# Attention on one core: the next head's key loads stand three steps earlier among the DMA transposes

## The chip, the core and the metric

The kernel runs on one core of one Trainium2 chip. The metric is the time of one execution on the device, in microseconds (us), and less is better. Matrix products run on TensorE (PE; PEld is its weight load), elementwise work on VectorE (DVE), ScalarE (ACT) and GpSimd (POOL). SyncE (SP) computes nothing: it holds a list of waits and DMA issues and goes through it strictly in order.

## The reference

One block of a network over an image with 512 channels and 64 x 64 places, so 4096 tokens: attention with four heads of width 128 and a relative position bias, added to the input, and then a layer that sends each token through one of eight 512 x 512 matrices. The part that matters here:

```python
qkv = jnp.einsum('oc,bchw->bohw', w_qkv, fmap)
q, k, v = jnp.split(qkv, 3, axis=1)
q, k, v = map(to_heads, (q, k, v))            # 4 heads, 4096 tokens, width 128
q = q * SCALE
sim = jnp.einsum('bhid,bhjd->bhij', q, k)     # 4096 x 4096 for each head
sim = sim + rel_pos_bias(q, rel_height, rel_width)
attn = jax.nn.softmax(sim, axis=-1)
out = jnp.einsum('bhij,bhjd->bhid', attn, v)
...
x = x + _L0_conv_ref(_ln_c(x), L0_conv_w_qkv, L0_conv_rel_height, L0_conv_rel_width)
t = t + _L0_ffn_ref(_ln_t(t), L0_ffn_W)
```

## The kernel before

The kernel has three stages one after another: `project` (layer norm, q, k, v and bias products, written to HBM as pairs of half-precision tensors, a high and a low part), `attend` (the attention, from about 365 us to 1856 us of the span), and `bin_experts` (the last layer).

The change is in `attend`. It works through 64 blocks of 256 queries (`QB`), 16 blocks (`NBQ`) to a head. A block has 8 steps (`STEPS`): two tiles of 128 queries (t) by four chunks of 1024 keys (c), so step s is t = s // 4, c = s % 4. Here "step 15.4" means block 15, step 4. The blocks are written out one after another in Python (L622 and L681), so each engine's list is one fixed sequence. Pieces of a step:

- PE `score` (L739): six matrix products of a query tile with a key chunk, into one of three PSUM pairs. It waits for the key chunk (`k_loaded`, L746, at the start of a head in effect), and for `low` of the step seven before it (L748). It signals `scored`.
- DVE `bias` (L879): adds the position bias that POOL made (L713) and finds the row maximum.
- ACT `exponent` (L824) and `high` (L836), which stand five steps behind `score` in the code: the exponential, and its rounding to half precision into the buffer `r_both[c]`. There is one such buffer per chunk, so `high` of a step waits until the transpose of the step four before it has landed (`turned`, L840).
- DVE `low` (L897): the remainder of that rounding into the same buffer, six steps behind `score`; it signals `lo_done`.
- SP `turn` (L650): waits for `hi_done` and `lo_done` of its step and issues one DMA transpose (L657) of `r_both[c]` into `p_both`, where the weights lie transposed.
- PE `weigh` (L759): 13 steps behind `score`, products of the transposed weights with the values. At an even step it waits for the transposes of both query tiles of a chunk (`turned`, L765), so `weigh` at step n.0 needs `turn` of step n.4.

A head's keys lie in one buffer, `k_sb`, of four chunks of 512 KB, with no second buffer: the next head's chunk c may be loaded only when the last block of the head has scored that chunk for its second tile, at step 4 + c. `next_k` (L661) does that, in blocks 15, 31 and 47 only: it waits for `scored` of step n.(4 + c) and issues the load (L75). The values have the same arrangement (`next_v`, L668, L638), in blocks 16, 32 and 48. Twice in four blocks, in odd blocks, SP also issues the store and load of two tiles (L648, L644), four bias loads (L90, L94) and a load of queries (L80). All of this and the 512 transposes stand in SP's one list, in the order of L681 to L703.

Before the change the load of chunk c stands directly ahead of the transpose of step n.c, c = 0 to 3, of the same last block.

Of the kernel before, what the change touches and what calls it, by code (L numbers as in the profile page):

```python
# [28 lines left out]
CPT = T // CH  # L29
# [43 lines left out]
def load_k_chunk(sp, k_dram, k_sb, h, c, loaded):  # L73
    keys = slice(c * CH, (c + 1) * CH)
    sp.dma_start(k_sb[:, :, keys], k_dram[h, :, :, keys]).then_inc(loaded, 16)  # L75


def load_q(sp, q_dram, q_sb, group, loaded):
    h, b = divmod(group, NB)
    sp.dma_start(q_sb[:, :, :], q_dram[h, :, :, b * B:(b + 1) * B]).then_inc(loaded, 16)  # L80


def load_bias_group(sp, rel_dram, lw, lh, group, loaded):
    h, b = divmod(group, NB)
    for xx in range(P // SIDE):
        own = slice(xx * SIDE, (xx + 1) * SIDE)
        src = rel_dram[h, b * B:(b + 1) * B, :].rearrange("(k x y) r -> x y k r", x=P // SIDE, y=SIDE)[xx]

        by_column = bass.AP(src.tensor, src.offset + (SIDE - 1), [[REL - 1, SIDE], [P * REL, TPB], [1, SIDE]])
        sp.dma_start(lw[own, :, :], by_column).then_inc(loaded, 16)  # L90

        by_row = bass.AP(src.tensor, src.offset + (P + SIDE - 1 - xx) - b * (B // SIDE),
                         [[REL, SIDE], [P * REL - P // SIDE, TPB], [1, SIDE]])
        sp.dma_start(lh[own, :, :], by_row).then_inc(loaded, 16)  # L94
# [433 lines left out]
def attend(nc, sem, q_dram, k_dram, v_dram, rel_dram, x_t, h1_dram, stats, first, mv, ident, scales, k_sb, q_sb,  # L528
# [4 lines left out]
    STEPS = TPQ * CPT  # L533
# [7 lines left out]
    BY_DMA = JPC - 1  # L541
    TAIL_LAG = 8
    PAIRS_PER_BLOCK = STEPS // 2
    FIRST_LAG, FIRST_STEP = 3, 3

    with ExitStack() as ctx:
# [54 lines left out]
        def weights_of(like, s):  # L601

            return pair_ps[(like * STEPS + s + CPT) % PAIRS]
# [21 lines left out]
        with nc.Block() as block:  # L625

            @block.sync
            def _(sp):

                sp.sem_inc(biased, BEHIND)  # L630

                def place(dram, group):
                    h, b = divmod(group, NB)
                    return dram[b * B:(b + 1) * B, h * DH:(h + 1) * DH].rearrange("(k p) d -> p k d", p=P)

                def load_v(h, c):
                    own = slice(c * 2 * CH, (c + 1) * 2 * CH)
                    sp.dma_start(v_sb[:, own], v_dram[h, :, own]).then_inc(v_loaded[c], 16)  # L638

                def load_bias(group):  # L640
                    load_bias_group(sp, rel_dram, lw[group % RINGS], lh[group % RINGS], group, bias_loaded[group % RINGS])

                def load_x(group):
                    sp.dma_start(x_own[:, :, :], place(x_t, group)).then_inc(x_loaded, 16)  # L644

                def store_out(group):
                    sp.wait_ge(o_done, PER_GROUP * (group + 1))
                    sp.dma_start(place(h1_dram, group), o_out[:, :, :]).then_inc(stored, 16)  # L648

                def turn(n, s):  # L650
                    t, c = divmod(s, CPT)
                    own = slice(t * P, (t + 1) * P)
                    if t == 0 and n >= 2:
                        sp.wait_ge(weighed, (n - 2) * STEPS + 2 * (c + 1))
                    sp.wait_ge(hi_done, n * STEPS + s + 1)
                    sp.wait_ge(lo_done, n * STEPS + s + 1)
                    sp.dma_start_transpose(p_both[n % 2][c][:, :, :, own].rearrange("p j s q -> p (j s) q"),  # L657
                                           r_both[c][:, 0:BY_DMA, :, :].rearrange("p j s k -> p (j s k)")) \
                      .then_inc(turned[c], 16)

                def next_k(n, c):  # L661

                    h, b = divmod(n, NBQ)
                    if b == NBQ - 1 and h + 1 < HEADS:
                        sp.wait_ge(scored, n * STEPS + (TPQ - 1) * CPT + c + 1)
                        load_k_chunk(sp, k_dram, k_sb, h + 1, c, k_loaded[c])

                def next_v(n, c):  # L668

                    h, b = divmod(n, NBQ)  # L670
                    if b == 0 and 0 < h < HEADS:
                        sp.wait_ge(weighed, (n - 1) * STEPS + 2 * (c + 1))
                        load_v(h, c)

                load_k_chunk(sp, k_dram, k_sb, 0, CPT - 1, k_loaded[CPT - 1])
                load_bias(1)
                load_q(sp, q_dram, q_sb[1], 1, q_loaded[1])
                for c in range(CPT):
                    load_v(0, c)
                load_x(0)  # L680
                for n in range(NBLK + 2):  # L681
                    next_k(n, 0)
                    for s in range(STEPS):
                        if n < NBLK:
                            turn(n, s)
                        if 0 <= s < CPT - 1:
                            next_k(n, s + 1)
                        if s % 2 == 1:
                            next_v(n, s // 2)
                        last = n % PER_GROUP == PER_GROUP - 1  # L690
                        group = n // PER_GROUP
                        if s == 2 and last and group >= 1:
                            store_out(group - 1)
                            if group < GROUPS:
                                load_x(group)
                        if s == 3 and last and group + 2 < GROUPS:
                            sp.wait_ge(biased, group * PER_GROUP * STEPS + BEHIND)
                            load_bias(group + 2)
                        if s == 4 and last and group + 2 < GROUPS:
                            sp.wait_ge(scored, group * PER_GROUP * STEPS)  # L700
                            ring = (group + 2) % RINGS
                            load_q(sp, q_dram, q_sb[ring], group + 2, q_loaded[ring])
                sp.wait_ge(stored, GROUPS * 16)  # L703
# [34 lines left out]
            def _(pe):  # L738
# [20 lines left out]
                def weigh(n, like, s):  # L759
# [3 lines left out]
                    if s % 2 == 0:  # L763
                        pe.wait_ge(v_loaded[c], 16 * (n // NBQ + 1))
                        pe.wait_ge(turned[c], 16 * TPQ * (n + 1))  # L765
                        pe.wait_ge(tail_copied, n * PAIRS_PER_BLOCK + CPT // 2 + c // 2 + 1)
                    for i in range(TILES_PER_STEP):
# [8 lines left out]
                def turn_tails(n, like, s):  # L776

                    pe.wait_ge(lo_done, n * STEPS + s + 2)
                    if like >= 1 or s >= 2:
                        pe.wait_ge(tail_copied, n * PAIRS_PER_BLOCK + s // 2)  # L780
                    if s == TURN_STEP + 1 and like >= 1:
# [9 lines left out]
                def turn_out(n, like):  # L791
                    pe.wait_ge(o_copied, n + 1)
                    if like < NBLK - 1:
                        pe.wait_ge(tail_copied, (n + 1) * PAIRS_PER_BLOCK + TURN_STEP // 2 + 1)
                    else:
                        pe.wait_ge(tail_copied, (n + 1) * PAIRS_PER_BLOCK)
                    if like >= 1:
# [23 lines left out]
            def _(act):  # L821
# [14 lines left out]
                def high(n, like, s):  # L836
                    t, c = divmod(s, CPT)
                    act.wait_ge(exp_done, n * STEPS + s + 1)
                    if t or like:
                        act.wait_ge(turned[c], 16 * (n * TPQ + t))  # L840
                        act.wait_ge(tail_turned, n * PAIRS_PER_BLOCK + (s - CPT) // 2 + 1)
                    act.activation(r_both[c][:, :, 0, :], weights_of(like, s)[:, :].rearrange("p (j k) -> p j k", k=P),  # L842
                                   ACT.Copy, scale=2.0 ** P_UP).then_inc(hi_done, 1)

                def copy_tails(n, like, s):

                    t, c = divmod(s, CPT)
                    own = slice(t * P, (t + 1) * P)
                    act.wait_ge(tail_turned, n * PAIRS_PER_BLOCK + s // 2 + 1)
                    if t == 0 and like >= 2:  # L850
# [556 lines left out]
```

## Time and profile before

| | us |
|---|---|
| median of 3 runs | 2058.21 (2058.19 to 2062.74) |
| profiled execution, whole | 2063.11 |
| its span in the trace | 2061.3 |
| PE busy in the span | 1903.4 (92%) |
| DVE busy | 1612.0 (78%) |
| ACT busy | 1483.7 (72%) |
| POOL busy | 1091.7 (53%) |
| DMA transposes a_p<-a_r | 512 |
| key loads k<-k_halves | 16, of them 12 in `next_k` |

SP has no busy time in the profile, because all of its instructions are waits and issues; its issues are seen in the timeline as rows of SPq, with the time that each issue held SP. A key load is an issue of SPq at L75, a transpose one at L657. The time from an issue to its landing is a separate figure of the same view.

### The profile page before, as it was taken

The page shows a single profiled execution, that of the slowest core. Times are in us where ns is not written, and L with a number is a line of the kernel's source. Part 1 is how long each engine was busy: PE and PEld are TensorE (multiplying, and loading weights), DVE is VectorE, ACT ScalarE, POOL GpSimd, SP SyncE. Part 2 cuts the span into 40 slices and gives each one's busy share as a digit, 9 for nine tenths or more (in the row PEclk, how much of TensorE's full clock was granted, in tenths as well). Part 3 has the DMA queues.
Part 4 walks back from the last instruction along what each step waited for, and adds up shares of the span by engine and source line. Part 5 has one row for each costly group of instructions (what it writes and reads, how often), then busy time and mean ns, then how long its engine had stood idle before and what let it go on. Part 6 is the DMA issues. An engine that isn't in the chain of part 4 may idle for free. (4 is left out here: it accounts for less than half of the span.)

```text
span 2061.3 us, 37590 instructions
## 1 busy us (share of the span) xinstructions
PE 1903.4 (92%) x12708; PEld 1353.1 (66%) x12709; DVE 1612.0 (78%) x2737; ACT 1483.7 (72%) x2084; POOL 1091.7 (53%) x675
## 2 busy tenths in 40 slices
PE   4999999799999989999998999999899999981997
PEld 3777777366666655666665566666566666661776
DVE  5443442799999978999998899999889999977664
ACT  3333333698999978989998799999889999973111
POOL 1000000866666655766666566666566666624454
PEclk9999999899999999999999999999999999995999
DMA  4445545899999999999999999999999999996343
GB/s 154 151 137 160 166 148 164 177 181 192 188 187 188 192 213 187 191 182 194 187 187 218 200 184 185 189 189 191 211 211 187 186 187 190 188 169 189 112 144 97
DMA packets 1090341, 368.70 MB, mean 179 GB/s; under 512 B 979070, under 2 KB 1069694, under 8 KB 1090176
## 3 DMA queue, kind: packets, MB, share of 16 engines
q1 hardware_dynamic: 1083776, 347.65, 85.5%
q0 software_dynamic: 6400, 18.92, 2.9%
q8 instruction: 94, 1.54, 0.3%
q14 instruction: 71, 0.58, 0.1%
HBM read 72.84 MB, written 60.85 MB: 65 GB/s over the span
## 5 line engine op out<-in xcount | busy, mean ns | idle before, releaser
L713 POOL TENSOR_TENSOR a_pos<-bias_by_column,bias_by_row 128x1024 f32<-128x1024 f32 x512 | 973.0, 1901 | 812.0 <-DVE a_tops L884 453.0
L900 DVE SCALAR_TENSOR_TENSOR a_r<-a_pair,a_r 128x1024 f16<-128x1024 f32 x512 | 624.5, 1220 | 94.2 <-ACT a_r L842 86.6
L884 DVE CUSTOM_DVE_ANT_0 a_rows<-a_pair,a_pos 128x1024 f32<-128x1024 f32 x512 | 624.9, 1220 | 49.7 <-PE a_pair L69 32.9
L832 ACT ACTIVATE a_pair<-a_rows,a_neg_top,scales 128x1024 f32<-128x1024 f32 x512 | 619.4, 1210 | 46.0 <-DVE a_tops L884 45.6
L842 ACT ACTIVATE a_r<-a_pair 128x1024 f16<-128x1024 f32 x512 | 522.6, 1021 | 49.3 <-issue 23.1
L67 PE MATMUL a_o<-a_p,a_v 128*128 128x256 f16 x1792 | 489.1, 273 | 35.7 <-DMA a_p<-a_r 35.6
L69 PE MATMUL a_o<-a_p,a_v 128*128 128x256 f16 x1792 | 489.3, 273 | 0.0
L68 PE MATMUL a_o<-a_p,a_v 128*128 128x256 f16 x1792 | 489.3, 273 | 0.0
L67 PE MATMUL a_pair<-k,q 128*128 128x512 f16 x1024 | 391.3, 382 | 27.9 <-DVE a_r L900 11.2
L68 PE MATMUL a_pair<-k,q 128*128 128x512 f16 x1024 | 391.1, 382 | 0.0
L69 PE MATMUL a_pair<-k,q 128*128 128x512 f16 x1024 | 390.9, 382 | 0.0
L67 PEld LDWEIGHTS a_o<-a_p,a_v 128*128 128x128 f16 x1792 | 175.4, 98 | 79.6 <-issue 42.6
L436 DVE SCALAR_TENSOR_TENSOR p_out<-p_bank,scales,p_out 128x512 f16<-128x512 f32 x96 | 72.0, 750 | 193.8 <-ACT p_out L359 193.8
L359 ACT ACTIVATE p_out<-p_bank,scales 128x512 f16<-128x512 f32 x96 | 66.0, 688 | 186.9 <-PE p_bank L69 186.9
L68 PEld LDWEIGHTS a_o<-a_p,a_v 128*128 128x128 f16 x1792 | 175.4, 98 | 37.3
L852 ACT ACTIVATE a_p_tail<-a_turn 128x512 f16<-128x512 f16 x256 | 152.0, 594 | 63.5 <-PE a_turn L787 52.4
L69 PEld LDWEIGHTS a_o<-a_p,a_v 128*128 128x128 f16 x1792 | 175.6, 98 | 20.6
L69 PEld LDWEIGHTS a_pair<-k,q 128*128 128x128 f16 x1024 | 100.8, 98 | 122.8 <-issue 3.5
L67 PEld LDWEIGHTS a_pair<-k,q 128*128 128x128 f16 x1024 | 100.6, 98 | 106.1 <-issue 16.1
L68 PEld LDWEIGHTS a_pair<-k,q 128*128 128x128 f16 x1024 | 100.8, 98 | 67.8 <-issue 1.9
L787 PEld LDWEIGHTS a_turn<-a_ident_half,a_r 128*128 128x128 f16 x1024 | 79.1, 98 | 64.2 <-DVE a_r L900 3.8
L1173 ACT ACTIVATE f_xfhi<-f_turn 128x512 fp32r<-128x512 f32 x40 | 24.0, 599 | 124.1 <-PE f_turn L1131 124.1
(154 smaller groups left out, 2371.3 us busy)
## 6 DMA issues: line engine op xcount, KB each, us to landing
rel_products<-p_rel SPq DMA_DIRECT2D x32, 512.0 KB, 3.1
p_x<-x_t SPq DMA_DIRECT2D x8, 1024.0 KB, 5.8
q_halves<-p_out SPq DMA_DIRECT2D x32, 256.0 KB, 2.6
k_halves<-p_out SPq DMA_DIRECT2D x32, 256.0 KB, 2.6
v_halves<-p_out SPq DMA_DIRECT2D x32, 256.0 KB, 2.3
q<-q_halves SPq DMA_DIRECT2D x32, 256.0 KB, 3.9
k<-k_halves SPq DMA_DIRECT2D x16, 512.0 KB, 5.1
a_v<-v_halves SPq DMA_DIRECT2D x16, 512.0 KB, 5.0
```

Source lines behind the costliest of these rows:

```text
L67: pe.matmul(out, w_lo, m_hi, start=first, stop=False)
L68: pe.matmul(out, w_hi, m_lo, start=False, stop=False)
L69: return pe.matmul(out, w_hi, m_hi, start=False, stop=last)
L359: act.activation(half_of(idx, 0), whole_of(idx), ACT.Copy, scale=scale_of(idx)).then_inc(hi_done, 1)
L436: dve.scalar_tensor_tensor(out=half_of(idx, 1), in0=whole_of(idx), scalar=scale_of(idx), in1=half_of(idx, 0), op0=ALU.mult, op1=ALU.subtra ...
L713: pool.tensor_tensor(pos[c][:, :].rearrange("p (x y) -> p x y", y=SIDE), lw[own][:, k, :].unsqueeze(1).to_broadcast([P, CH // SIDE, SIDE]) ...
L787: mm = pe.transpose(tail_ps[:, k * P:(k + 1) * P], r_both[c + i][:, BY_DMA, half, :], ident_half[:, :])
L832: act.activation(weights_of(like, s)[:, :], rows[s][:, :], ACT.Exp, bias=neg_top[:, t:t + 1], scale=scales[:, TRUE_LOGITS:TRUE_LOGITS + 1] ...
L842: act.activation(r_both[c][:, :, 0, :], weights_of(like, s)[:, :].rearrange("p (j k) -> p j k", k=P), ACT.Copy, scale=2.0 ** P_UP).then_in ...
L852: act.activation(p_tail[like % 2][:, c:c + 2, :, own].rearrange("p c s q -> p (c s) q"), tail_ps[:, :].rearrange("p (x q) -> p x q", q=P), ...
L884: dve.tensor_tensor_reduce(rows[s][:, :], score_of(like, s)[:, :], pos[c][:, :], 1.0, -3.0e38, ALU.add, ALU.max, tops[:, t, c:c + 1]) \
L900: dve.scalar_tensor_tensor(out=r_both[c][:, :, 1, :], in0=weights_of(like, s)[:, :].rearrange("p (j k) -> p j k", k=P), scalar=2.0 ** P_UP ...
```

## The change

`K_EARLY = 3` steps are added. In `attend`'s list of SP each key load is put three steps ahead of where it stood. With the old order the load of chunk 0 stood ahead of `turn` of step n.0 of the head's last block, now it stands ahead of step 5 of the block before; chunk 1 ahead of step 6, chunk 2 ahead of step 7, and chunk 3 ahead of step n.0. The waits themselves (`scored` of step n.(4 + c)) and the number of instructions are the same, and no other engine's list changes.

```diff
@@ -541,6 +541,7 @@
     BY_DMA = JPC - 1
     TAIL_LAG = 8
     PAIRS_PER_BLOCK = STEPS // 2
+    K_EARLY = 3
     FIRST_LAG, FIRST_STEP = 3, 3
 
     with ExitStack() as ctx:
@@ -679,12 +680,12 @@
                     load_v(0, c)
                 load_x(0)
                 for n in range(NBLK + 2):
-                    next_k(n, 0)
                     for s in range(STEPS):
+                        ahead, c = divmod(s + K_EARLY, STEPS)
+                        if c < CPT:
+                            next_k(n + ahead, c)
                         if n < NBLK:
                             turn(n, s)
-                        if 0 <= s < CPT - 1:
-                            next_k(n, s + 1)
                         if s % 2 == 1:
                             next_v(n, s // 2)
                         last = n % PER_GROUP == PER_GROUP - 1
```

## Rows read from the trace of the kernel before

**Rows 1.** Busy time by window around blocks 15 and 16; first line names the columns.

```profile
core 0: us, PE busy (x) PEld busy (x) DVE busy (x) ACT busy (x) POOL busy (x), PEclk, DMA share, GB/s
691.00:714.00 23.00, 23.00 (x172) 15.99 (x170) 20.90 (x35) 20.98 (x31) 15.06 (x10) 1.00 1.12 200
714.00:737.00 23.00, 20.32 (x146) 13.10 (x145) 18.59 (x31) 18.31 (x27) 13.84 (x9) 1.00 1.11 231
```

**Rows 2.** Waits (waiting <- waited for: us, times, longest), and one from PE's timeline.

```profile
PEld a_pair L67 <- DMA k<-k_halves: 10.1, 8, 2.4
...
PE a_pair L67 <- DMA k<-k_halves: 7.9, 8, 2.1
...
726.93 0.39 PE L67 MATMUL a_pair<-k,q 128*128 128x512 f16 x1 [1.17 <-DMA k<-k_halves]
```

**Rows 3.** PE's timeline: start, duration, instruction, idle before it and its releaser.

```profile
791.11 0.27 PE L67 MATMUL a_o<-a_p,a_v 128*128 128x256 f16 x1 [2.39 <-DMA a_p<-a_r]
...
1533.42 0.37 PE L67 MATMUL a_o<-a_p,a_v 128*128 128x256 f16 x1 [3.09 <-DMA a_p<-a_r]
```

**Rows 4.** SP's timeline, `turn` 14.4 to 14.7: start, time that SP was held.

```profile
704.13 2.18 SPq L657 DMA_TRANSPOSE a_p<-a_r  x1
...
706.95 2.90 SPq L657 DMA_TRANSPOSE a_p<-a_r  x1
...
709.94 1.56 SPq L657 DMA_TRANSPOSE a_p<-a_r  x1
...
712.38 1.73 SPq L657 DMA_TRANSPOSE a_p<-a_r  x1
```

**Rows 5.** SP on: chunk 0, `turn` 15.0, 15.3, 17.4, 18.0 and 18.1.

```profile
714.16 1.02 SPq L75 DMA_DIRECT2D k<-k_halves  x1
715.29 2.37 SPq L657 DMA_TRANSPOSE a_p<-a_r  x1
...
727.72 3.98 SPq L657 DMA_TRANSPOSE a_p<-a_r  x1
...
786.84 1.58 SPq L657 DMA_TRANSPOSE a_p<-a_r  x1
...
795.64 2.10 SPq L657 DMA_TRANSPOSE a_p<-a_r  x1
...
798.67 1.58 SPq L657 DMA_TRANSPOSE a_p<-a_r  x1
```

**Rows 6.** Timelines: last products of scores 15.4, 31.4, 47.4; `low` 14.5; `high` 15.2.

```profile
708.90 0.38 PE L69 MATMUL a_pair<-k,q 128*128 128x512 f16 x1
...
1081.21 0.38 PE L69 MATMUL a_pair<-k,q 128*128 128x512 f16 x1
...
1452.46 0.38 PE L69 MATMUL a_pair<-k,q 128*128 128x512 f16 x1
...
705.65 1.23 DVE L900 SCALAR_TENSOR_TENSOR a_r<-a_pair,a_r 128x1024 f16<-128x1024 f32 x1 [0.40 <-ACT a_r L842]
...
717.95 1.02 ACT L842 ACTIVATE a_r<-a_pair 128x1024 f16<-128x1024 f32 x1
```

**Rows 7.** SP's timeline: `turn` 30.5 to 30.7 together; `turn` 46.5, 46.6, 46.7.

```profile
1081.11 5.88 SPq L657 DMA_TRANSPOSE a_p<-a_r  x3
...
1451.47 1.57 SPq L657 DMA_TRANSPOSE a_p<-a_r  x1
...
1453.29 1.90 SPq L657 DMA_TRANSPOSE a_p<-a_r  x1
...
1455.95 1.54 SPq L657 DMA_TRANSPOSE a_p<-a_r  x1
```

**Rows 8.** All 512 transposes: time that SP was held (ns), who waited, time to landing.

```profile
L657 SPq DMA_TRANSPOSE a_p<-a_r x512: 1295/1954/5034, 380.0 to 1846.8; - x171
...
  PE a_o L67: 35.6, 32
...
DMA to landing us min/median/max: 3.9/4.6/7.4
```

## The prediction

> **What bounds the kernel now.** The chain of work that ended last covers the last stage only, so it says nothing of the attention, where the change lies. I read the windows first, then who waited for whom, then the timelines of PE and SP side by side. Away from the places where a head ends, PE is busy all of the time (23.00 of 23 us just ahead of the first of them), with a granted clock of 1.00 and the DMA engines counted above 1 [rows 1]. As soon as the next head's keys are loaded, PE falls to 20.32 of 23 us at the same clock, while the DMA traffic rises from 200 to 231 GB/s [rows 1]. So only the stretches after the three head changes have anything to give; everywhere else PE is the bound and does not meet the change.
>
> Two kinds of idle stand on PE in those stretches. One is named after the key load: 7.9 us in 8 waits on PE, 10.1 us by its weight loads, the longest of the first head change 1.17 us at 726.93 [rows 2]. This is the wait that an earlier load can remove. The other is named after the transposes: 35.6 us in 32 waits in all [rows 8], among them 2.39 us at 791.11 after the first head change and 3.09 us at 1533.42 after the third [rows 3]. It comes later than the first kind, and the question is whether what is won at the keys is simply waited for again at the transposes.
>
> SP answers it. Up to 14.7 SP goes from one transpose to the next with gaps, that is, it waits for `low`: 14.5 starts 706.95 - (705.65 + 1.23) = 0.07 us after its `low` has ended [rows 4, 6]. From the load of chunk 0 at 714.16 SP's rows follow each other with 0.05 to 0.1 us between them (0.43 us once, ahead of 15.6) for 83.6 us, to 795.64 + 2.10 = 797.74; the next start, 798.67, is the first behind a real gap [rows 5]. In that stretch stand 25 transposes, four key and four value loads, two stores and two loads of tiles, eight bias loads and two of queries. A transpose holds SP for 1.95 us as the median and up to 5.03 [rows 8]; 15.3 took 3.98, behind its group's extra traffic [rows 5]. So SP, not any compute engine, sets the pace for 83.6 us. The waits that the profile ascribes to SP in this stretch name ACT's and PE's later signals, which fall inside long issues; the starts, back to back, are the evidence that it waited for none of them. The stretch acts on the end of the kernel in one place: PE's `weigh` 17.0 needs `turn` 17.4, issued at 786.84 [rows 5], and starts at 791.11 after the idle [rows 3]. After that PE is saturated again. The other two head changes have the same shape.
>
> **What the change does to SP's list, part by part.** It removes and adds no instruction. It moves 12 issues, four at each of three head changes, and with each its wait for `scored`. What counts is when SP's back-to-back stretch begins and how much lies in it, because its end at 17.4 is what PE waits for.
>
> First head change. With the new order chunk 0 stands ahead of `turn` 14.5. SP is through with 14.4 at 704.13 + 2.18 = 706.31 [rows 4], but chunk 0 may go only when score 15.4 has ended, at 708.90 + 0.38 = 709.28 [rows 6]. SP therefore stands still for 2.97 us, while `low` 14.5 is done at 706.88. Queued behind it on SP are `turn` 14.5 and everything after it. From 709.3 on I expect no further stop: chunk 1 stands behind an issue of chunk 0 (1.02 us) and a transpose of at least 1.6 us, so it is reached at 712 or later, about when score 15.5 ends, which is one step of PE (about 2.8 us) later than 15.4; chunks 2 and 3 are reached later still, with some slack. Before the change the same part of the list had gaps of its own: 706.95 - 706.31 = 0.64, 709.94 - 709.85 = 0.09 and 712.38 - 711.50 = 0.88 us [rows 4]; beyond the 0.1 us that every pair of issues has, they come to 1.3. Everything from 15.3 on has exactly the same issues ahead of it as before. It thus comes later by 2.9 - 1.3 = 1.6 us, if each issue holds SP as long as it did.
>
> Second. SP is through with 30.4 some 0.1 us ahead of the start of 30.5, at 1081.01 [rows 7]; score 31.4 ends at 1081.21 + 0.38 = 1081.59 [rows 6]. SP stops for 0.5 us. The three transposes that stood there took 5.88 us together, close to three medians, without gaps to be used up [rows 7, 8]. Later by 0.5 us.
>
> Third. SP is free at 1451.37, score 47.4 ends at 1452.46 + 0.38 = 1452.84 [rows 6, 7], so it stops for 1.4 us. Of the old gaps, 0.25 ahead of 46.6 and 0.76 ahead of 46.7 [rows 7], some 0.8 us are used up. Later by 0.6 us.
>
> Sum: 1.6 + 0.5 + 0.6 = 2.7 us later at the three `turn`s that PE waits for, and the end of the kernel with them. On the other side stand the waits for keys. With chunk 0 issued at about 709.3 instead of 714.16 it lands some 5 us sooner, and all of PE's 7.9 us at the keys should go. I cost that gain at nothing, because what hides it is SP's stretch: PE arrives earlier at the transposes of blocks 15 to 17 and waits longer there. If that cover were not there, the whole of it, up to 10.1 us, would show.
>
> The transposes that are moved back also have readers: 14.5 is issued near 710.4 instead of 706.95, 14.6 near 714 instead of 709.94, 14.7 near 718 instead of 712.38, 15.0 near 721 instead of 715.29. The first reader of 14.6 is `high` 15.2, which started at 717.95 [rows 6]. With a landing 3.9 to 7.4 us after the issue, 4.6 as the median [rows 8], 714 + 4.6 = 718.6, or 720 to 721 under load. So ACT should wait here by 1 to 3 us, in about the place where PE waited for the keys. I put that at nothing as well, for the same reason: `low` 15.2 then ends near 723 at the latest, and SP gets to that transpose only at about 726.
>
> A median transpose holds SP for 1.95 us and lands 4.6 us after its start [rows 8], so issuing is some 40% of it. The Trainium skill (DMA: Bandwidth & Descriptors, section Issuing engines are not separate DMA queues) says that the time a sequencer spends on starting a DMA is usually small beside the DMA itself; by that SP's order would be nearly free, the 2.7 us would vanish, and the trace does not agree.
>
> **How it stands to the runs.** The sum is made on an execution of 2063.11 us, 4.9 us above the median. It is a difference of a few stops of one engine and should hold for either. 2058.2 + 2.7 = 2060.9 us, or +0.13%.
>
> **The rivals.** (a) The waits for keys are real and are gained. If the issue times of the transposes in the stretch are long only because the key loads stand among them (15.3 took 3.98 us with all of that in flight, 15.0 only 2.37 [rows 5]), then spreading the loads to an earlier place shortens the stretch, and PE keeps what it wins: 7.9 to 10.1 us [rows 2], 2048 to 2050. For it speaks that the DMA engines move 200 GB/s before and 231 in the stretch [rows 1], so there was some room ahead. Against it speaks that the stretch reaches 60 us past the last key load, and that in the window ahead the DMA share was already above 1. The Trainium skill (the same page, section Rules for kernel authors) advises to issue a DMA early and to wait for it late, which is this outcome.
>
> (b) Slower. The delay of the transposes is not absorbed. It acts in the loop `low` n.s, `turn` n.s, `high` of four steps later, `low` of that step: each of 14.5 to 15.0 is 3.5 to 5.5 us later, and behind it ACT and then SP itself are late. It decides from the point where `low` 15.1 or 15.2 ends after SP has reached it, so that SP stops again within the stretch. By the times above the margin is about 3 us. If it is used up, each head change costs the 2 to 3 us of ACT's wait on top of the shift: 3 x 2.5 + 2.7 = 10 us, 2068.
>
> (c) The change does not do what it says: the earlier place has no effect because the wait for `scored` holds the loads where they were. The scores end at 709.28, against an issue at 714.16, so this needs PE to be about 5 us later, which nothing here does. It would give 2058.
>
> **How the numbers follow.** The forecast, a shift of 1 to 4 us: 0.69. Rival (a), whole or by more than half: 0.13. Rival (b): 0.12. Rival (c) or a smaller part of (a): 0.06. A measurement of this kernel can tell about 0.3% (6.2 us) from no change, so the limits are 2052.0 and 2064.4. Faster has rival (a) but for a small part: 0.12. Slower has rival (b) and the upper edge of the forecast, since the three runs and the profiled one already spread by 4.9 us: 0.13. The rest, 0.75, is no change. The range that should hold 8 in 10 reaches from 2051, just above (a), to 2067, just below (b).
>
> **What would show it.** Right, if in the changed trace the key loads are issued near 709.3, 712.5, 717 and 721, SP shows a gap of about 3 us ahead of the first, PE's waits on the key loads are gone, the waits of PE and ACT on the transposes have grown by about as much, and the 15.3 and 17.4 transposes start 1 to 3 us later relative to score 15.4. If the back-to-back stretch is shorter than 83.6 us plus the three transposes by several us, rival (a) is at work. If SP shows gaps of more than 0.5 us between 15.0 and 17.4, it is (b). The prediction is wrong at its root if the time that a transpose holds SP depends on what lies around it so much that the sum of the same issues is not the same.

## The result, and the profile after

The change makes the kernel slightly slower: a median of 2066.1 us in 15 runs (2062.73 to 2071.38) against 2061.08 us in 15 runs of the kernel before (2057.51 to 2063.36). The ratio is 1.0028, with a 95% interval of 1.002 to 1.0035, so 4 to 7 us more. The forecast was +2.7 us, with a range of 2051 to 2067.

The list of waits of the changed kernel, for PE (waiting, waited for, total, times, longest). It answers to [rows 2] and [rows 8]:

```profile
PE a_o L67 <- DMA a_p<-a_r: 37.8, 30, 3.4
...
PE a_pair L67 <- DVE a_r L901: 18.7, 15, 4.3
```

The line of PE on the key loads, 7.9 us before, is not in the list any more. PE's wait on `low` (DVE a_r) stands there with 18.7 us, where it had 11.2 before. The time PE waited for keys is now time it waits for `low`, which waits for `high`, which waits for a transpose. PE's own timeline shows the new name at the first two scores that it had waited for, and a longer wait for a transpose at a `weigh` behind them (last column: idle before, and what ended it):

```profile
724.64 0.38 PE L67 MATMUL a_pair<-k,q 128*128 128x512 f16 x1 [0.78 <-DVE a_r L901]
729.38 0.38 PE L67 MATMUL a_pair<-k,q 128*128 128x512 f16 x1 [1.76 <-DVE a_r L901]
739.53 0.27 PE L67 MATMUL a_o<-a_p,a_v 128*128 128x256 f16 x1 [2.86 <-DMA a_p<-a_r]
```

SP's timeline of the changed kernel from `turn` 14.4 on (start, time that SP was held); it answers to [rows 4, 5]:

```profile
702.82 2.53 SPq L658 DMA_TRANSPOSE a_p<-a_r  x1
707.96 0.57 SPq L75 DMA_DIRECT2D k<-k_halves  x1
708.62 3.26 SPq L658 DMA_TRANSPOSE a_p<-a_r  x1
711.94 0.58 SPq L75 DMA_DIRECT2D k<-k_halves  x1
712.61 3.17 SPq L658 DMA_TRANSPOSE a_p<-a_r  x1
715.84 0.59 SPq L75 DMA_DIRECT2D k<-k_halves  x1
716.52 2.34 SPq L658 DMA_TRANSPOSE a_p<-a_r  x1
718.91 0.83 SPq L75 DMA_DIRECT2D k<-k_halves  x1
719.85 8.58 SPq L658 DMA_TRANSPOSE a_p<-a_r  x3
728.48 0.58 SPq L649 DMA_DIRECT2D h<-a_o_out  x1
729.12 0.49 SPq L645 DMA_DIRECT2D a_x_own<-x_t  x1
729.71 2.82 SPq L658 DMA_TRANSPOSE a_p<-a_r  x1
...
786.66 1.63 SPq L658 DMA_TRANSPOSE a_p<-a_r  x1
```

The scores 15.4 and 31.4 of the changed kernel end 0.38 us behind these two starts of PE, at 707.93 and 1081.97:

```profile
707.55 0.38 PE L69 MATMUL a_pair<-k,q 128*128 128x512 f16 x1
...
1081.59 0.38 PE L69 MATMUL a_pair<-k,q 128*128 128x512 f16 x1
```

SP is through with 14.4 at 705.35 and stands still until 707.96, right behind the score's end: a stop of 2.61 us. From there it goes back to back. Two rows compare what follows. `turn` 15.3 starts 729.71 - 707.93 = 21.78 us after score 15.4 has ended, before it was 727.72 - 709.28 = 18.44. `turn` 17.4, for which PE waits, starts 786.66 - 707.93 = 78.73 us after it, before 77.56. So 3.3 us were lost up to 15.3, and 2.2 of them came back on the way to 17.4.

The last place to look at is PE's restart. First the windows of the changed kernel (PEclk is the third number from the right), which answer to [rows 1], then its timeline:

```profile
714.00:737.00 23.00, 19.59 (x139) 12.55 (x136) 17.61 (x30) 17.52 (x25) 12.91 (x9) 1.00 1.06 223
783.00:806.00 23.00, 18.85 (x121) 12.13 (x120) 16.11 (x30) 15.52 (x23) 11.54 (x7) 0.85 0.93 176
```

```profile
790.96 0.37 PE L67 MATMUL a_o<-a_p,a_v 128*128 128x256 f16 x1 [2.42 <-DMA a_p<-a_r]
791.13 0.42 PE L68 MATMUL a_o<-a_p,a_v 128*128 128x256 f16 x1
...
793.47 0.63 PE L67 MATMUL a_pair<-k,q 128*128 128x512 f16 x1
```

The same in the kernel before, from its windows and timeline; its first row of `weigh` 17.0 stands in [rows 3]:

```profile
783.00:806.00 23.00, 18.89 (x125) 12.03 (x124) 16.89 (x31) 16.41 (x24) 12.13 (x8) 0.93 1.01 185
```

```profile
791.76 0.27 PE L67 MATMUL a_o<-a_p,a_v 128*128 128x256 f16 x1
...
792.69 0.63 PE L67 MATMUL a_pair<-k,q 128*128 128x512 f16 x1
```

The granted clock over 783 to 806 is 0.85 against 0.93. The products of `weigh` 17.0 run at the lower of the two levels (1.2 GHz) from the first one on in the changed kernel, in the kernel before only from about the tenth on. They take 793.47 - 790.96 = 2.51 us against 792.69 - 791.11 = 1.58. That is another 0.9 us, on the path that sets the end, and it is not won back: the next score ends 5.28 us after the restart against 4.35 before.

### The profile page after: what moved, and what is told of

Its sections match the earlier page's. It is cut to its first block and busy times, and to the rows that moved or that the text cites. A ratio compares the mean times of both kernels' runs of the same rounds, so it can differ in the third digit from the quotient of the medians.

```text
span 2063.8 us, 37590 instructions
## 1 busy us (share of the span) xinstructions
PE 1908.2 (92%) x12708; PEld 1357.1 (66%) x12709; DVE 1612.1 (78%) x2737; ACT 1483.9 (72%) x2084; POOL 1092.4 (53%) x675
## 2 busy tenths in 40 slices
DMA packets 1090341, 368.70 MB, mean 179 GB/s; under 512 B 979070, under 2 KB 1069694, under 8 KB 1090176
## 5 line engine op out<-in xcount | busy, mean ns | idle before, releaser
L67 PE MATMUL a_pair<-k,q 128*128 128x512 f16 x1024 | 391.7, 383 | 24.3 <-DVE a_r L901 18.7
```

The costliest lines, as they stand in the source:

```text
L67: pe.matmul(out, w_lo, m_hi, start=first, stop=False)
```

## The experiments

All ratios are to runs of the kernel before on the same chip at the same time; the runs were made in several groups on different chips, so two of them are compared by their ratios and not by their times. The last column of the table is a reading of the traces by one measure: the time from the end of score n.4 of a head's last block to the landing of `turn` (n + 2).4, the transpose that PE waits for, summed over the three head changes. It is 243.2 us in the kernel before (81.6 for the first). Each trace is one execution, so this column has no interval.

| kernel | ratio, 95% interval | us against before | three head changes, trace |
|---|---|---|---|
| the change | 1.0028 (1.002 to 1.0035) | +5.8 | +4.3 |
| one step ahead | 0.999 (0.9979 to 1.0001) | -2 | -0.1 |
| two steps ahead | 1.001 (1.0 to 1.0021) | +2 | -0.5 |
| four steps ahead | 1.0097 (1.0079 to 1.0115) | +20 | +22.3 |
| spare buffers, no waits | 1.0005 (0.9994 to 1.0017) | +1 | -1.2 |
| the waits alone | 1.0039 (1.0025 to 1.0053) | +8 | +8.8 |
| no key loads | 0.9934 (0.9918 to 0.995) | -14 | -16.9 |
| no key loads, waits | 0.9933 (0.9912 to 0.9954) | -14 | -11.6 |
| small loads, no waits | 0.9931 (0.991 to 0.9953) | -14 | -13.1 |
| loads by ACT | 1.0041 (1.0027 to 1.0055) | +8 | +11.1 |
| loads by POOL | 1.0064 (1.0039 to 1.0089) | +13 | +9.3 |
| second key buffer | 0.9949 (0.9934 to 0.9965) | -11 | -16.9 |
| and half of the values | 0.9926 (0.991 to 0.9941) | -15 | -26.0 |

**Is it SP's stop?** Two theories: S, the cost is that SP stops for the score with transposes queued behind it; T, the cost is that transposes lie behind key loads, wherever SP stops.

```diff
-    K_EARLY = 3
+    K_EARLY = 2
```

> K_EARLY = 2 instead of 3: chunk 0 stands ahead of transpose 14.6. Theory S (SP's stop for the score is the cost): in the trace of before SP was through with 14.5 at 709.85 and score 15.4 ended at 709.28, so there is no stop, and the time is that of before, a difference of -1 to +2 us. Theory T (the cost is that four transposes lie behind four key loads, wherever SP stops): three transposes still do, so about three quarters of the 5 us that the change costs stay, +3.5 to +4.5 us. Both expect PE's waits on the key loads to be gone or under 1 us.

Measured: a ratio of 1.001 (1.0 to 1.0021), about 2 us, and no wait of PE on a key load that counts. SP's rows at the first head change show no gap of more than 0.2 us ahead of the first load. This is the upper edge of what S expected, and below T's 3.5; the interval (0 to 4.3 us) reaches into both, so this run alone does not decide between them.

```diff
-    K_EARLY = 3
+    K_EARLY = 4
```

> K_EARLY = 4 instead of 3: chunk 0 stands ahead of transpose 14.4. Theory S: SP stops from the end of 14.3 to the end of score 15.4, some 5.2 us instead of 2.6, at each of three head changes, so 7 to 8 us more than the change, +12 to +14 us against before. Theory T: nothing more lies behind the loads than a fifth transpose, +1 us over the change, +6 us against before.

Measured: 1.0097 (1.0079 to 1.0115), 20 us more. S has the sign and T is out by far, but S, too, was short. SP's timeline of this kernel says why:

```profile
700.85 2.02 SPq L658 DMA_TRANSPOSE a_p<-a_r  x1
708.44 0.57 SPq L75 DMA_DIRECT2D k<-k_halves  x1
709.10 2.38 SPq L658 DMA_TRANSPOSE a_p<-a_r  x1
711.53 0.91 SPq L75 DMA_DIRECT2D k<-k_halves  x1
712.53 3.13 SPq L658 DMA_TRANSPOSE a_p<-a_r  x1
719.33 0.55 SPq L75 DMA_DIRECT2D k<-k_halves  x1
```

There is the expected stop (5.57 us ahead of 708.44) and a second one of 3.7 us, from 715.66 to 719.33, which the expectation did not have. Chunk 2 waits for score 15.6. PE reaches that only after `weigh` 14.0, and `weigh` 14.0 needs the very transpose, 14.4, that SP had held back:

```profile
714.92 0.37 PE L67 MATMUL a_o<-a_p,a_v 128*128 128x256 f16 x1 [3.47 <-DMA a_p<-a_r]
```

So with one more step the delay goes once around through PE and comes back to SP.

**The same order without the stop.**

```diff
-    sp.wait_ge(scored, n * STEPS + (TPQ - 1) * CPT + c + 1)
-    load_k_chunk(sp, k_dram, k_sb, h + 1, c, k_loaded[c])
+    sp.wait_ge(k_spare_loaded[c % 2], 16 * (2 * h + c // 2))
+    sp.dma_start(k_spare[c % 2][:, :, :], k_dram[h + 1, :, :, c * CH:(c + 1) * CH]) \
+      .then_inc(k_spare_loaded[c % 2], 16)
```

PE's wait for the keys of a later head is left out with it, here and in the other three runs without such keys.

> The order of the change, but the 12 key loads go to two spare buffers and wait for no score (all heads are scored with the first head's keys, so the output is not that of the reference). SP's list has the same issues of the same size in the same places and no stop. Theory S: the stretch begins at the end of transpose 14.4 and the old gaps are used up: 1 to 2 us earlier at each head change than before, -2 to -5 us against before. Theory T: as the change, +5 us.

Measured: 1.0005 (0.9994 to 1.0017), where the change has 1.0028. The intervals do not meet: with the same DMAs in the same places, taking the wait away takes the loss away. T is wrong as the whole cause. But the gain of 2 to 5 us that S expected did not come. SP's rows (L660 the transposes, L669 the loads to the spare buffers):

```profile
704.50 1.65 SPq L660 DMA_TRANSPOSE a_p<-a_r  x1
706.20 1.34 SPq L669 DMA_DIRECT2D a_k_spare<-k_halves  x1
707.63 3.37 SPq L660 DMA_TRANSPOSE a_p<-a_r  x1
711.05 0.59 SPq L669 DMA_DIRECT2D a_k_spare<-k_halves  x1
711.73 3.05 SPq L660 DMA_TRANSPOSE a_p<-a_r  x1
```

Transposes 14.6 and 14.7 had held SP for 1.56 and 1.73 us [rows 4]; next to the key loads 14.5 to 14.7 hold it for 2.3 to 3.4. The room that the old gaps seemed to offer was in part not there.

This run is also the test of rival (a): no score waits for a key load in it, no stop is paid for, and it is not faster than the kernel before. While SP's loaded stretch stands behind them, PE's 7.9 us at the keys are worth nothing.

**The waits without the loads behind them.** The kernel before, its loads in their old places, and the change's waits alone in the new ones:

```diff
+                        ahead, c = divmod(s + 3, STEPS)
+                        if c < CPT:
+                            await_score(n + ahead, c)
                         if n < NBLK:
                             turn(n, s)
```

`await_score` waits for the score as the change does, and issues nothing.

> The kernel before, with its key loads in their old places, and the change's waits for the scores alone, in the new places (ahead of transposes 14.5, 14.6, 14.7 and 15.0). SP stops as in the change, 1.5 to 2.6 us at a head change, and then has only light transposes until the old place of chunk 0. Theory S (the stop shifts the loaded stretch): 0.5 to 2 us a head change, +2 to +5 us against before. If the stop costs only when key loads follow it at once, as the run with waits and no loads suggests: 0 to +1 us. PE's waits on the key loads stay at 6 to 8 us.

Measured: 1.0039 (1.0025 to 1.0053), 8 us: more than S expected, and the alternative of 0 to 1 us is out. The rows of `turn` 14.4 to 14.7, and of chunk 0:

```profile
705.77 2.01 SPq L657 DMA_TRANSPOSE a_p<-a_r  x1
...
711.10 1.54 SPq L657 DMA_TRANSPOSE a_p<-a_r  x1
...
713.92 1.53 SPq L657 DMA_TRANSPOSE a_p<-a_r  x1
...
716.73 1.52 SPq L657 DMA_TRANSPOSE a_p<-a_r  x1
...
718.30 1.11 SPq L75 DMA_DIRECT2D k<-k_halves  x1
```

Score 15.4 ends at 710.93 here. The old place of chunk 0 is reached at 718.30, 7.4 us later; before it was 4.9 us later. SP stops for 3.32 us ahead of 14.5, and then, with no load between them, each transpose of 1.5 us is followed by a wait of 1.28 us for the next score, one step of PE later. So SP moves in step with PE and loses the rest of several steps, not one stop. In the change the loads fill that time. The run therefore shows that waits on SP cost time with the loads in their old places, but it overstates the price of the change's one stop.

**What is a head change made of?** First without the loads, then with the waits only, then with small loads.

```diff
-                    if b == NBQ - 1 and h + 1 < HEADS:
-                        sp.wait_ge(scored, n * STEPS + (TPQ - 1) * CPT + c + 1)
-                        load_k_chunk(sp, k_dram, k_sb, h + 1, c, k_loaded[c])
+                    return
```

> The 12 key loads of the later heads and their waits are left out (all heads are scored with the first head's keys, so the output is not that of the reference). If SP's back-to-back stretch is what a head change costs, it gets shorter by four issues of 0.6 to 1.0 us and by what their traffic adds to the transposes next to them, together about 1.7 us a load: 6 to 7 us a head change, -18 to -20 us against before. If PE's waits on the key loads were what counted before, they alone go: -8 to -11 us.

Measured: 0.9934 (0.9918 to 0.995), 13.6 us: between the two expectations, 1.1 us a load.

```diff
                         sp.wait_ge(scored, n * STEPS + (TPQ - 1) * CPT + c + 1)
-                        load_k_chunk(sp, k_dram, k_sb, h + 1, c, k_loaded[c])
+                        own_wait(sp, passed)
```

> The order of the change with SP's 12 waits for a score, and no key loads (all heads are scored with the first head's keys, so the output is not that of the reference). Against the run without loads and waits (2046.6) it has SP's stop of 1.5 to 2.6 us at each head change alone. Theory S: the stop shifts the stretch as in the change, +4 to +6 us, about 2051 to 2053. If the stop costs only because key loads come behind it: +0 to +1 us.

Measured: 0.9933 (0.9912 to 0.9954). By the ratios it does not differ from the run without waits, so the second expectation is the nearer one; the traces have `turn` 17.4 landing some 5 us later in the sum of three head changes (-11.6 against -16.9). With intervals of 3 to 4 us each way the two readings are not in conflict, and this remains undecided. It is the one run whose time speaks for a stop being cheap when little is queued behind it.

```diff
-    sp.dma_start(k_spare[c % 2][:, :, :], k_dram[h + 1, :, :, c * CH:(c + 1) * CH]) \
+    sp.dma_start(k_spare[c % 2][:, :, 0:CH // 8], k_dram[h + 1, :, :, c * CH:c * CH + CH // 8]) \
```

> As the run with spare buffers and no wait, but each of the 12 loads moves an eighth of the keys (64 KB instead of 512). SP issues as many DMAs in the same places. If the slots on SP are what a head change costs, the time stays near that run, 2057 to 2061 against 2060 for before. If it is the traffic of the loads that makes the transposes hold SP longer, it comes near the run without key loads, 2047 to 2051.

Measured: 0.9931 (0.991 to 0.9953), like no loads at all, although SP issues just as many DMAs, and a small one holds it as long as a large one (0.58 to 1.29 us each at the first head change). The slots on SP are nearly free; the traffic of the loads, with which the transposes around them hold SP longer, is what costs: 14.5 to 14.7 hold it for 2.36, 1.57 and 1.35 us here, against 3.37, 3.05 and 2.29 with loads of 512 KB.

**Another queue for the loads.**

```diff
                         if late:
+                            if late[2] < CPT and late[1] % NBQ == NBQ - 1 and late[1] < NBLK - 1:
+                                more_keys(act, late[0], late[2])
                             exponent(*late)
```

`more_keys` waits for the score and issues the load of the chunk, with semaphores of its own; SP issues none of the 12.

> The 12 key loads are issued by ACT, each ahead of the exponential of step n.c, where the score that frees the chunk has already ended; SP holds no key load and no wait for a score. The keys come at nearly the time of the change. If the slots on SP count, each head change gets 2.5 to 4 us shorter, -6 to -12 us against before. If the traffic counts, nothing is gained at the transposes and ACT pays 12 issues of 0.05 to 1 us beside them: -3 to +6 us against before. Against the change it is faster by its stop in both cases.

Measured: 1.0041 (1.0027 to 1.0055), 8 us, just above the higher of the two expected ranges, and not faster than the change, which both cases had expected. The median landing time of DMAs between 700 and 740 us (issue, count, KB, us):

```profile
k<-k_halves ACTq DMA_DIRECT2D x4, 512.0 KB, 11.8
```

And two transposes of SP in the same stretch, 15.0 and 15.1:

```profile
715.70 7.25 SPq L668 DMA_TRANSPOSE a_p<-a_r  x1
...
723.04 8.34 SPq L668 DMA_TRANSPOSE a_p<-a_r  x1
```

Loads that had landed in 4.7 to 5.1 us take 11.8, and transposes that had held SP for 2.4 to 3.2 us take 7 to 8. Running side by side, both suffer, and the core's DMA engines even move less between 700 and 740 us (191 GB/s; before 216). Most of the loss is at the transposes (+11.1 us in the table), and PE still waits 7.6 us for the keys themselves, which it does not in the change.

```diff
                         if like < NBLK:
+                            if s < CPT and like % NBQ == 0 and like > 0:
+                                more_keys(pool, n - 1, s)
                             position(n, like, s)
```

> The 12 key loads are issued by POOL ahead of the bias sum of step s of the next head's first block, where the score has ended. POOL is idle for a third of each step. As with ACT: -6 to -12 us against before if the slots on SP count, -3 to +3 us if the traffic does.

Measured: 1.0064 (1.0039 to 1.0089), above both expectations: between 700 and 740 us the key loads land in 8.6 us, as the median. It is uneven, though. In its one trace the second head change is 2.1 us shorter than before, with landings of 5.2 to 7.4 us, and the third 9.4 us longer, with landings up to 17.6.

**One step ahead.** K_EARLY = 1.

> K_EARLY = 1: chunk 0 stands ahead of transpose 14.7. No stop, and keys one step sooner than before. Theory S and a stretch bound by its traffic: as before, -2 to +2 us (K_EARLY = 2 gave +0.1%). If the keys' waits counted, one step sooner wins most of them: -5 to -8 us.

Measured: 0.999 (0.9979 to 1.0001). As S and a stretch bound by its traffic have it. It says less of the keys' waits than was hoped, since 4.9 of PE's 7.9 us of them are still there in the trace. With two steps at 1.001 and three at 1.0028, the cost begins where the wait for the score becomes a stop.

**The traffic taken out of the stretch.**

```diff
+        k_odd = sb("a_k_odd", [P, 2, T], F16)
+        keys_of = [k_sb, k_odd]
...
+                    if b in K_BLOCKS and h + 1 < HEADS:
+                        c = K_BLOCKS.index(b)
+                        sp.wait_ge(scored, h * NBQ * STEPS)
+                        sp.wait_ge(k_loaded[c], 16 * (h + 1))
+                        load_k_chunk(sp, k_dram, keys_of[(h + 1) % 2], h + 1, c, k_loaded[c])
```

> A second key buffer of 16 KB a partition: the next head's four key chunks are loaded in blocks 4, 6, 8 and 10 of the head, where SP has gaps, and nothing is loaded for keys at the head change. If the traffic in the loaded stretch is what a head change costs, this wins what the run without key loads won, -12 to -15 us against before. If the loads cost the same wherever they are, 0.

Measured: 0.9949 (0.9934 to 0.9965), 10.5 us faster: most, though not all, of what the run without key loads had won, and a little short of the 12 to 15 us expected. The head changes themselves are as short as without loads (-16.9 us in the table), but by the traces the rest of the first three heads, where the loads now stand, gives back 7.1 us (1.5, 2.9 and 2.7).

> The same, and half of the values (chunks 0 and 1) likewise in a second buffer, loaded in blocks 6 and 8 of the head before; chunks 2 and 3 stay at their place. Six further loads of 512 KB leave the stretch: at the 1.1 us a load of the run without key loads, another -5 to -9 us, -18 to -23 us against before.

Measured: 0.9926 (0.991 to 0.9941), 15 us faster than before and the fastest kernel of the study whose output is that of the reference. Its edit is the same for value chunks 0 and 1, with `V_BLOCKS = (6, 8)`. PE's window 714 to 737 is full:

```profile
714.00:737.00 23.00, 23.00 (x169) 15.70 (x168) 21.76 (x39) 21.43 (x30) 16.04 (x10) 1.00 0.95 180
```

The head change comes 6 us later in this run (score 15.4 ends at 715.38), so the fair window is 720 to 743, and there PE is busy for 21.02 of 23 us, against 20.32 from 714 on before. The further gain was 5 us, at the lower end of the 5 to 9 expected, and the whole was short of the 18 to 23. The traces say why: the head changes are 26.0 us shorter, but the rest of the first three heads is 15.4 us longer (4.9, 6.5 and 4.0), with 18 loads of 512 KB now in it. A load costs less there, but not nothing.

## Why the prediction was right, and where its sum was short

**The mechanism.** SP's list is the bound after a head change, and the keys' waits are covered by it: shown. They are gone in the changed kernel and in the run with spare buffers, and neither is faster. That rules out rival (a) as a gain from waits or from spreading the loads. What rival (a) said of the cause, that issue times are long because the loads stand among the transposes, is true (small loads: 0.9931); but moving the loads three steps moves that cost, it does not remove it. One sentence of the prediction was too strong: that only the stretches after the head changes have anything to give. Of the 35.6 us that PE waited for transposes, 16.2 lie away from the head changes, in the rest of the four heads (5.9, 4.8, 3.3 and 2.2). There, too, PE is not far from waiting for SP, and the loads of the second buffers cost something.

**The stop.** Shown as the cause of the loss: without it 1.0005, with it 1.0028, and with the waits alone, which stop SP for longer, 1.0039. Rival (c) falls too: the loads go out 0.03 us after the score's end.

**The sum, +2.7 us against +5.8 (1.0028 of 2061).** The range held and so did the sign, but the shift of 1 to 4 us, to which the prediction gave 0.69, was too small. (The median of 2066.1 us is 5.2 above the forecast of 2060.9, because the kernel before had 2061.08 in these runs and 2058.21 in the three of the prediction.) The mis-sized term is the shift of `turn` 17.4 and its two fellows, put at 1.6 + 0.5 + 0.6. Aligned to the score, the traces show 1.2 + 1.3 + 2.0 = 4.4 us. The condition behind the term, "if each issue holds SP as long as it did", is the part that failed. One can see it by splitting the time from the score's end to `turn` 15.3 (31.3, 47.3) into the time for which the twelve issues from 14.5 to the load of tiles held SP, and the rest, which holds where SP began and the gaps between its issues (a rest below nothing means that the first of the twelve went out ahead of the score's end):

| us, to `turn` | before | of it held | rest | changed | of it held | rest | shift of the holds | shift of the rest |
|---|---|---|---|---|---|---|---|---|
| 15.3 | 18.44 | 19.07 | -0.63 | 21.78 | 20.79 | 0.99 | 1.7 | 1.6 |
| 31.3 | 19.71 | 19.28 | 0.43 | 21.92 | 20.93 | 0.99 | 1.7 | 0.6 |
| 47.3 | 18.99 | 18.54 | 0.45 | 22.31 | 21.32 | 0.99 | 2.8 | 0.5 |

The rest, which is what the prediction added up, came out at 1.6 + 0.6 + 0.5 = 2.7 us, as forecast. The stop at the second head change was 1.5 us instead of 0.5 (SP was through with 30.4 at 1080.53, and score 31.4 ended at 1081.97), but that did no harm: SP had only got there sooner, and the order behind it starts at the score's end in either case. What the sum left out is the holds:

- Up to 15.3, 31.3 and 47.3 the same issues held SP for 6.2 us more. At the first head change 14.6 and 14.7 hold it for 3.17 and 2.34 us instead of 1.56 and 1.73.
- From there to 17.4 and its fellows they held it for 5.0 us less, 4.4 of them at 15.3, 31.3 and 47.3 alone: 15.3 holds it for 2.82 instead of 3.98 [rows 5]. That goes with the key loads having moved away from it; no run tested it alone.
- At the third head change there is 0.5 us more of gaps on the way. Together 2.7 + 6.2 - 5.0 + 0.5 = 4.4 us. So the sum of all holds grew by 1.2 us only, by two large shifts that almost cancel, and that is luck: the prediction had named holds that depend on what lies around them as the sign of being wrong at its root.

A term was missing altogether: the clock of PE. At the first head change it fell before the first product of `weigh` 17.0 in place of after the ninth, and the next score ended 0.9 us later after the restart. At the second `weigh` 33.0 takes 0.9 us longer as well, but the clock is also back sooner, and the next score ends 4.42 us after the restart against 4.35: nearly nothing is lost. At the third it is 4.40 against 4.12, another 0.3. Together 4.4 + 1.2 = 5.6 us at the three head changes, against 5.8 by the ratio. Why the clock fell earlier stays open. The idles just ahead of the restarts are nearly the same (2.42 us against 2.39 [rows 3] at the first, 3.20 against 3.09 at the third), and in the run with K_EARLY = 1 the next score comes 4.08 us after the first restart behind a longer idle of 3.07 us. No run held the clock fixed, so it is not shown that these 1.2 us belong to the change.

That the traces come so near the ratio is partly luck too: the two profiled executions differ by only 2.5 us in their whole spans (2061.3 and 2063.8), because the one of the changed kernel was 1.35 us ahead when score 15.4 ended (707.93 against 709.28) and won 1.3 us more in the last stage, and the change acts in neither place.

**Rival (b)**, the delayed transposes, was half there. ACT did wait for them, as predicted (1.50 us ahead of `high` 15.2, 2.50 us ahead of `high` 15.4), and PE behind it; SP did not stop again, so it cost nothing at `turn` 17.4. The run with four steps shows where it decides: one step further the loop closes through `weigh` 14.0, and the loss is 20 us.

**Issue early, wait late.** The Trainium skill's advice to issue a DMA early and to wait for it late (DMA: Bandwidth & Descriptors, Rules for kernel authors) did not pay here: the early issue had to wait for a buffer, and on an in-order list that wait holds what is behind it. It did pay with a second buffer (0.9949), and there by taking the loads' traffic out of the loaded stretch. That issuing costs little beside the DMA itself (the Trainium skill, same page, Issuing engines are not separate DMA queues), with which the prediction had disagreed, is borne out for the plain loads: their 12 slots cost nothing that could be measured. For the transposes it is not, since one holds SP for 1.95 of its 4.6 us [rows 8]. How much longer they hold it at a head change follows the traffic.

## What to carry to other kernels

On a queue that works in order, an early place for an issue is worth no more than its wait allows: compare when the queue reaches the new place with when the buffer is free, and count everything queued behind. A wait that can be seen on the busiest engine is a gain only if nothing else is late right after it; follow it to the next idle of that engine first. Where a stretch is bound by DMA traffic, order does little, and a second buffer, filled where the queue has gaps, does more. Price the traffic at its new place too: here 7 of 17 us and 15 of 26 us came back there.

## What the runs showed that was not expected

Two queues side by side were worse than one here. Key loads from ACT landed after 11.8 us and from POOL after 8.6 in place of about 5, while beside those from ACT two transposes held SP for 7.25 and 8.34 us. The Trainium skill (DMA: Bandwidth & Descriptors, Queues, rings and completion order) says that a DMA engine takes turns between queues packet by packet. The direction fits: of the kernel's 1.09 million packets, as the profile counts them, 979,070 are under 512 B, so a turn of a transpose may move far less than a turn of a load. It does not say why the engines should move less in sum (191 GB/s against 216), and no run here tested the sizes of packets, so the cause stays open.

The other surprise is how much a transpose's hold depends on what is in flight, with no change in the transpose itself: 1.5 us behind a wait (the waits alone), 2.3 to 3.4 next to a 512 KB load (spare buffers). A load next to it is not the only cause, though. In the kernel before, 16.0 held SP for 3.62 us and 17.1 for 3.47, each with another transpose directly ahead of it and directly behind it.
